# Centred output weights, norm scaling and tile casts on other engines, in a four-stage sandwich kernel

## The edit

Wo, w2T and W_ctx are centred along their output axis on the chip, once, by VectorE, so that the results of the three layers have mean zero. The scaling by 1/std and the residual addition are then one instruction without the mean. The normed copies for the experts and for the scan are made by ScalarE as `x * rstd + bias`, with the bias from a small VectorE instruction. The q projection reads xT itself; the upper half of each tile's split is cast by ScalarE and the lower is subtracted by GpSimd, both double buffered. The experts' input is split straight out of PSUM, upper part by ScalarE. The router's product goes behind the first expert. Turns for the scan go behind those of w_T. Slot 16 has two scan steps instead of four, so eight are late. In slot 16 the output copies come earlier in ScalarE's list.

```diff
+STEPS[NT] = STEPS[NT][:2]
 STEPS[NT + 1] = [STEPS[NT][-1] + 1, STEPS[NT][-1] + 2]
...
+            def tile_lower(t):
+                pool.wait_ge(xt_hi_ready, t + 1)
+                pool.tensor_tensor(xt_lo[:, t % 2], tile_T(t), xt_hi[:, t % 2].bitcast(F32),
+                                   ALU.subtract).then_inc(xt_split_ready, 1)
...
@@ tensor engine
-                if prepared is not None:
-                    scan_transposes(prepared)
                 if not first and not last:
                     bank_free(s, "wt0")
                     turn("wt0", w_T)
                     bank_free(s, "wt1")
                     turn("wt1", w_T)
+                if prepared is not None:
+                    scan_transposes(prepared)
...
-                if s in EXPERTS_AFTER:
-                    logits(EXPERTS_AFTER[s])
...
                     if i:
                         expert_out(g, i - 1)
+                    else:
+                        logits(g)
...
@@ scalar engine
-            def tile_input(s):
-                act.wait_ge(xT_ready, 1 if s < GT else NG)
-                act.activation(xt[s % 2], xT[:, s * P:(s + 1) * P], ACT.Copy).then_inc(xt_ready, 1)
+            def tile_upper(t):
+                act.wait_ge(xT_ready, 1 if t < GT else NG)
+                if t >= 2:
+                    act.wait_ge(filled[bank_of("v1")], USES[t - 2, "v1"])
+                act.activation(xt_hi[:, t % 2], tile_T(t), ACT.Copy).then_inc(xt_hi_ready, 1)
...
+            def row_normed(t):
+                act.wait_ge(c_bias_ready, t + 1)
...
+                act.activation(xn[:, t % (2 * GT), :], x[:, t, :], ACT.Identity, scale=c_rstd[:, 0:1],
+                               bias=c_bias[:, 0:1]).then_inc(xn_row_ready, 1)
+
+            def group_normed(g):
+                act.wait_ge(m_bias_ready, g + 1)
+                for k in range(GT):
+                    ins = act.activation(x_scan[:, k, :], x[:, GT * g + k, :], ACT.Identity, scale=m_rstd[:, k:k + 1],
+                                         bias=m_bias[:, k:k + 1])
+                ins.then_inc(x_scan_ready, 1)
...
@@ scalar engine, a slot
                 if prepared is not None:
-                    scan_input(prepared)
+                    group_normed(prepared)
+                if last:
+                    copy("o0", o_T[:, 0:G])
+                    copy("o1", o_T[:, G:2 * G])
                 if not first and not last:
                     copy("wt0", w_tok[:, 0:G])
                     copy("wt1", w_tok[:, G:2 * G])
+                if prepared is not None:
+                    scan_input(prepared)
...
                 behind(2)
+                if s >= 2:
+                    row_normed(s - 2)
                 if prepared is not None:
                     softplus_terms(prepared)
-                if not first:
+                if not first and not last:
                     copy("o0", o_T[:, 0:G])
                     copy("o1", o_T[:, G:2 * G])
...
             def expert_input(g):
                 act.wait_ge(moeT_filled, g + 1)
+                act.activation(xg_hi, bank[MISC][:], ACT.Copy).then_inc(xg_hi_ready, 1)
                 act.activation(group_T(g), bank[MISC][:], ACT.Copy).then_inc(moeT_ready, 1)
...
@@ vector engine
-                dve.tensor_scalar(a_val[:], y_sb[:, t % 2, :], a_mv[:, 0:1], a_rstd[:], ALU.subtract, ALU.mult)\
-                   .then_inc(a_scaled, 1)
-                dve.wait_ge(a_scaled, t + 1)
-                y_steps.mark(dve.tensor_tensor(row, row, a_val[:], ALU.add))
-                y_steps.wait()
+                dve.scalar_tensor_tensor(out=row, in0=y_sb[:, t % 2, :], scalar=a_rstd[:, 0:1], in1=row,
+                                         op0=ALU.mult, op1=ALU.add).then_inc(a_summed, 1)
+                dve.wait_ge(a_summed, t + 1)
...
-                dve.tensor_scalar(xn[:, t % (2 * GT), :], x[:, t, :], c_mv[:, 0:1], c_rstd[:],
-                                  ALU.subtract, ALU.mult).then_inc(xn_row_ready, 1)
+                dve.scalar_tensor_tensor(out=c_bias[:], in0=c_mv[:, 0:1], scalar=-1.0, in1=c_rstd[:],
+                                         op0=ALU.mult, op1=ALU.mult).then_inc(c_bias_ready, 1)
...
+            def centre(w, n):
+                mean = mean_row[:, 0:n]
+                centre_steps.mark(dve.tensor_reduce(mean, w, AX.X, ALU.add))
+                centre_steps.wait()
+                centre_steps.mark(dve.tensor_scalar(mean, mean, -1.0 / D, None, ALU.mult))
+                centre_steps.wait()
+                dve.tensor_tensor(w, w, mean.unsqueeze(2).to_broadcast([P, n, D]), ALU.add).then_inc(centred, 1)
...
             def split_x(g):
+                dve.wait_ge(xg_hi_ready, g + 1)
                 dve.wait_ge(moeT_ready, g + 1)
-                x_steps.mark(dve.tensor_copy(xg_hi, group_T(g)))
-                x_steps.wait()
-                dve.tensor_tensor(xg_lo, group_T(g), xg_hi.bitcast(F32), ALU.subtract).then_inc(x_split_ready, 1)
+                dve.tensor_tensor(xg_lo, bank[MISC][:], xg_hi.bitcast(F32), ALU.subtract).then_inc(x_split_ready, 1)
...
             def group_sum(g):
...
-                m_steps.mark(scaled([r_val[:, k, :] for k in range(GT)], moe_rows, r_mv, r_rstd))
-                m_steps.wait()
-                m_steps.mark(dve.tensor_tensor(rows, rows, r_val[:], ALU.add))
+                for k in range(GT):
+                    ins = dve.scalar_tensor_tensor(out=rows[:, k, :], in0=moe_rows[k], scalar=r_rstd[:, k:k + 1],
+                                                   in1=rows[:, k, :], op0=ALU.mult, op1=ALU.add)
+                m_steps.mark(ins)
...
             def group_end(g):
                 dve.wait_ge(m_rstd_ready, g + 1)
-                scaled([x_scan[:, k, :] for k in range(GT)], [x[:, GT * g + k, :] for k in range(GT)], m_mv, m_rstd)\
-                    .then_inc(x_scan_ready, 1)
+                dve.scalar_tensor_tensor(out=m_bias[:], in0=m_mv[:, :, 0], scalar=-1.0, in1=m_rstd[:],
+                                         op0=ALU.mult, op1=ALU.mult).then_inc(m_bias_ready, 1)
...
@@ vector engine, a slot
-                if s < NT - 1:
-                    dve.wait_ge(filled[bank_of("v1")], USES[s, "v1"])
-                    tile_split(s + 1)
+                if s in EXPERTS_AFTER:
+                    split_x(EXPERTS_AFTER[s])
...
+                if s == 0:
+                    dve.wait_ge(wo_in, 16)
+                    centre(Wo[:], NP)
+                elif s == 2:
+                    centre(w2T[:].rearrange("p e m d -> p (e m) d"), 2 * NE)
+                elif s == 3:
+                    dve.wait_ge(ssm_in, 16 * 8)
+                    centre(W_ctx[:].unsqueeze(1), 1)
```

More of the change, by code:

```diff
@@ L146, in sandwich @@
         y_sb = sb("y_sb", [P, 2, D])
-        a_val = sb("a_val", [P, D])
         a_stats, a_mv, a_var, a_rstd = sb("a_stats", [P, 6]), sb("a_mv", [P, 2]), sb("a_var", [P, 1]), sb("a_rstd", [P, 1])
-        c_stats, c_mv, c_var, c_rstd = sb("c_stats", [P, 6]), sb("c_mv", [P, 2]), sb("c_var", [P, 1]), sb("c_rstd", [P, 1])
+        c_stats, c_mv, c_var = sb("c_stats", [P, 6]), sb("c_mv", [P, 2]), sb("c_var", [P, 1])
+        c_rstd, c_bias = sb("c_rstd", [P, 1]), sb("c_bias", [P, 1])
         r_stats = sb("r_stats", [P, GT, 6])
@@ L160, in sandwich @@
         m_var = sb("m_var", [P, GT])
-        m_rstd = sb("m_rstd", [P, GT])
+        m_rstd, m_bias = sb("m_rstd", [P, GT]), sb("m_bias", [P, GT])
         Wq = sb("Wq", [P, H * DK])
         Wo = sb("Wo", [P, NP, D])
+        mean_row = sb("mean_row", [P, 2 * NE])
         Wk_hi, Wv_hi = [sb(n, [P, H * DK], F32R) for n in ("Wk_hi", "Wv_hi")]
-        xt_hi, xt_lo = sb("xt_hi", [P, P], F32R), sb("xt_lo", [P, P], F32R)
+        xt_hi, xt_lo = sb("xt_hi", [P, 2, P], F32R), sb("xt_lo", [P, 2, P], F32R)
         w2T = sb("w2T", [P, NE, 2, D])
@@ L225, in sandwich @@
         weights, weights_r = two_kinds("weights", 2 * H * DK + 4 * NE * HID)
-        arena, arena_r = two_kinds("arena", 15616)
+        arena, arena_r = two_kinds("arena", 15360)
         at = [0]
@@ L250, in sandwich @@
         q_alt = [part(4 * P) for _ in range(2)]
-        xt = [part(P) for _ in range(2)]
         S_sb, C_sb = [part(NP * DK) for _ in range(2)]
@@ L295, in dx_of, with tile_T @@
             return dx2[:, g % 2, :]
+        def tile_T(t):
+            return xT[:, t * P:(t + 1) * P]
         def group_T(g):
@@ L340, in sandwich @@
         drained = [sem(f"drained{b}") for b in range(RING)]
-        xt_ready = sem("xt_ready")
+        centre_step, centred = sem("centre_step"), sem("centred")
         kv_step, Wk_split_ready, Wv_split_ready = sem("kv_step"), sem("Wk_split_ready"), sem("Wv_split_ready")
-        xt_step, xt_split_ready = sem("xt_step"), sem("xt_split_ready")
+        xt_hi_ready, xt_split_ready = sem("xt_hi_ready"), sem("xt_split_ready")
         q_alt_in = [sem(f"q_alt_in{u}") for u in range(2)]
-        y_step, a_scaled = sem("y_step"), sem("a_scaled")
```

(58 more changed lines are left out.)

11 lines of the change are left out of this document (1 added, 10 removed).

## The program it belongs to

```python
x = x + _layernorm(hla(_layernorm(x), W_q, W_k, W_v, W_o))      # 16 heads of 64, second-order linear attention
x = x + _layernorm(moe(_layernorm(x), router_w, bias, w1, w3, w2, sw1, sw3, sw2))  # 8 experts, top 2 per token, 2 shared
x = x + _layernorm(scan(_layernorm(x), A_log, W_delta, W_B, W_C, gamma, beta, W_ctx, context_scale, W_imp))  # 16 states
x = x + _layernorm(ffn(_layernorm(x), Wr, W1, b1, W2, b2))      # 8 experts, 2 chosen from the mean token

def _layernorm(x, axis=-1, eps=1e-05):
    m = jnp.mean(x, axis=axis, keepdims=True)
    v = jnp.var(x, axis=axis, keepdims=True)
    return (x - m) / jnp.sqrt(v + eps)
```

## The kernel as it stood

| | kernel before |
|---|---|
| median of 3 runs | 780.61 us |
| the profiled execution | 778.07 us (its span 776.3 us) |
| TensorE matmuls busy | 642.4 us (83%) |
| VectorE busy | 508.1 us (65%) |
| ScalarE busy | 302.9 us (39%) |
| GpSimd busy | 299.7 us (39%) |
| 20 to 142 us | TensorE 118.79, VectorE 59.44 of 122 us |
| 142 to 292 us | TensorE 142.84, VectorE 96.86 of 150 us |
| 442 to 529 us | TensorE 78.39, VectorE 58.12 of 87 us |
| 529 to 549 us, the end of attention | TensorE 6.75, VectorE 14.36, GpSimd 17.25 of 20 us |
| 549 to 601 us, last expert group | TensorE 50.03 of 52 us |
| 601 to 659 us, late scan | TensorE 23.02, VectorE 52.49, GpSimd 45.34 of 58 us |
| 659 to 711 us, tail | TensorE 21.69, VectorE 30.49 of 52 us |
| 711 to 776 us, last layer | TensorE 52.72, VectorE 51.07 of 65 us |

### One profiled run, no edit

The page is one execution under the profiler, slowest core; times in us unless marked ns, Lnnn a source line. Parts: engine busy times, 40 slices in busy tenths (PEclk is TensorE's granted clock), DMA queues, the critical chain, the costliest instruction groups (busy, mean ns, idle before and its releaser), DMA issues. The chain is left out here.

```text
span 776.3 us, 16258 instructions
## 1 busy us (share of the span) xinstructions
PE 642.4 (83%) x6464; PEld 540.8 (70%) x6464; DVE 508.1 (65%) x1168; ACT 302.9 (39%) x586; POOL 299.7 (39%) x271
## 2 busy tenths in 40 slices
PE   4999998998999899979998996995699236544994
PEld 3889987897898788858987885884588001333773
DVE  6345554556467855767876658576555979576896
ACT  3443433233555522355554222552222233453451
POOL 2022221001367710156675003478400689231764
PEclk9999999999999999979999998997699559655998
DMA  9300000000344300033434000254400084001000
GB/s 323 98 16 16 15 16 1 1 1 15 87 124 112 109 28 1 2 79 89 124 101 106 1 1 31 76 116 114 160 1 1 4 277 155 0 1 55 1 27 28
DMA packets 34927, 48.77 MB, mean 63 GB/s; under 512 B 3746, under 2 KB 16420, under 8 KB 34468
## 3 DMA queue, kind: packets, MB, share of 16 engines
q1 hardware_dynamic: 34852, 47.73, 21.8%
HBM read 42.21 MB, written 1.31 MB: 56 GB/s over the span
## 5 line engine op out<-in xcount | busy, mean ns | idle before, releaser
L1177 ACT ACTIVATE arena<-bank 128x512 f32<-128x512 f32 x222 | 124.0, 594 | 109.2 <-PE bank L760 41.7
L1571 DVE TENSOR_TENSOR arena<-bank,arena 128x512 f32<-128x512 f32 x80 | 55.3, 692 | 69.9 <-ACT arena L1240 69.8
L1240 ACT ACTIVATE arena<-bank 128x512 f32<-128x512 f32 x80 | 47.8, 598 | 131.1 <-PE bank L972 131.1
L1591 DVE TENSOR_TENSOR arena<-bank,mask 128x512 f32<-128x512 f32 x128 | 79.4, 681 | 15.4 <-PE bank L817 14.5
L574 POOL TENSOR_TENSOR r_rstd<-r_var,neg_half 128x4 f32<-128x4 f32 x12 | 12.8, 1070 | 171.5 <-DVE r_var L1402 171.1
L951 PEld LDWEIGHTS bank<-w2T,arena 128*128 128x128 f32 x640 | 76.9, 191 | 2.8
L951 PE MATMUL bank<-w2T,arena 128*128 128x128 f32 x640 | 77.2, 275 | 0.0
L970 PE MATMUL bank<-arena_r,weights_r 128*128 128x512 f32 x160 | 68.7, 429 | 8.1 <-DVE arena_r L1491 5.1
L1139 ACT ACTIVATE bank<-delta,negA 128x512 f32<-128x512 f32 x64 | 43.9, 690 | 74.2 <-DVE hs L1467 39.8
L615 POOL TENSOR_TENSOR hc<-hs,bc_ring 128x512 f32<-128x512 f32 x39 | 49.9, 1280 | 58.6 <-DVE hs L1467 58.6
L1601 DVE TENSOR_TENSOR arena<-bank,arena 128x512 f32<-128x512 f32 x28 | 19.3, 690 | 73.6 <-PE bank L774 73.6
(11 more groups left out here) (196 smaller groups left out, 1391.9 us busy)
## 6 DMA issues: line engine op xcount, KB each, us to landing
bc_ring<-bc_rows SPq DMA_DIRECT2D x42, 512.0 KB, 4.9
arena<-bc_rows SPq DMA_DIRECT2D x22, 512.0 KB, 9.1
arena<-arena SPq DMA_DIRECT2D x32, 128.0 KB, 4.9
x<-x_dram SPq DMA_DIRECT2D x4, 256.0 KB, 7.4
weights<-w1T_dram SPq DMA_DIRECT2D x1, 1024.0 KB, 6.2
weights<-w3T_dram SPq DMA_DIRECT2D x1, 1024.0 KB, 8.5
w2T<-w2T_dram SPq DMA_DIRECT2D x1, 1024.0 KB, 10.7
arena<-W_dram SPq DMA_DIRECT2D x4, 256.0 KB, 3.0
```

The source lines that it names most:

```text
L1177: act.activation(dst, bank[bank_of(job)][:], ACT.Copy).then_inc(drained[bank_of(job)], 1)
L1240: act.activation(sil[:, m, :], bank[2 * m][:], ACT.Silu).then_inc(sil_ready, 1)
L1571: dve.tensor_tensor(hid[:, i % 2, m, :], bank[2 * m + 1][:], sil[:, m, :], ALU.mult)\
L1591: dve.tensor_tensor(dst, bank[bank_of(job)][:], mask[:], ALU.mult)\
```

## Forecast, written ahead of the run

The prediction took TensorE to bound the attention slots and expert groups. Its terms of 11, 5, 3, 2.5 and 1 us were summed as 22 us off 780.6 us, giving 758 us, range 749 to 770 us.

## Measured

New time over old: 0.9687, so faster.

The changed kernel takes 756.14 us (median of 4 runs, 755.98 to 758.03) against 781.0 us (779.39 to 782.58, 4 runs) for the kernel before: a ratio of 0.9687, with a 95% interval of 0.9662 to 0.9713, so 24.9 us less. Run again later, beside a kernel of the experiments, it took 757.75 us against 779.66 us: 0.9701 (0.9666 to 0.9736).

A forecast was written before the change was run, and what follows sets the result against it.

The forecast's parts named there:

- TensorE sets the time: Attention slots and expert groups: TensorE is busy for most of them, so work taken from VectorE saves only TensorE's waits.
- The way to end slower: Copies ahead of ScalarE's bank drains cost 21 us over 15 slots, late scan 5 us: 785 us; slower has chance 0.05.
- The group slots give 11 us back: k projections behind causal masks: scaled copy to ScalarE, fused scaling and addition, weighted-key transposes first; 11 of 16.7 us back.
- The experts' input gives 3 us: Four expert inputs lose the cast and half the subtraction; with the router's product behind the first expert, some 3 us.
- The last slot gives 5 us: Last attention slot, GpSimd busy 17.25 of 20 us: two scan steps leave, output copies earlier, row norm one pass less; 5 us.
- The two steps cost nothing late: Late scan: VectorE's lost 3.75 us copy about covers two added scan steps, GpSimd was idle for part; 1 us gained.
- The tail gives 2.5 us: Tail: an addition of 0.69 us dropped in each of four groups; 2.5 us.
- The rest gives nothing: Tile casts on ScalarE and GpSimd, and centring 29 blocks of weights once, run in TensorE's shadow: nothing gained.

The follow-up runs named there:

- a kernel of the experiments: The changed kernel with the split of each tile of 128 tokens (upper cast and lower subtraction) on VectorE again: 758.15 us, ratio 0.9702.

## Afterwards

### Why the prediction was right

The prediction said 758 us, and the kernel took 756.14 us. The main cause of the measured gain is that VectorE no longer makes the scaled copy of a group of four tiles ahead of the causal masks in the group slots. In two of the three group slots that copy took 4.9 us, the masks free the PSUM banks that the k projections wait for, and TensorE stood for 6.5 us. With the copy moved to ScalarE in the kernel before, and only the transposes for the scan and ScalarE's copy of them put later beside it, the time fell by 8.3 us (778.59 to 770.3 us), all of it in the stretches with the group slots (8.7 us in the traces). With the copy alone put back in the changed kernel, the time rose by 7.5 to 9.1 us (to 765.2 us), of which the traces show 6.5 us in the same stretches and 1.9 us behind them. That is a third of the 24.9 us, and more than any other part that was isolated.

Step by step:

- *TensorE sets the time, so VectorE's work is worth only the waits that it causes.* Right. VectorE lost 38.3 us of work and the span 20.0 us. With the casts of the 16 tiles back on VectorE the kernel took 758.15 us beside 757.75 us for the changed kernel. The way to end slower that the forecast feared, ScalarE's added copies holding TensorE by 1.4 us in each of 15 slots, did not come: slot 6 to 7 takes 20.74 us in both traces.
- *The group slots give 11 us back of a mask wait of 16.7 us.* Right in mechanism and nearly in size: the wait fell to 6.1 us, by 10.6 us. The moved copy, with the later transposes, brought it to 8.2 us and the other parts of the change took the rest. Three new waits for ScalarE's copy, 3.7 us together, took some back. Some came from the clock: behind the wait of 6.5 us the k matmuls ran at the lower clock, and behind the one of 2.1 us they did so in some executions only.
- *The experts' input gives 3 us.* With the entry put back alone the kernel took 760.42 us, 2.7 to 4.3 us more; in the trace two entries cost 1.9 to 2.1 us each, by a wait of 1.98 in place of 0.60 us and by matmuls at the lower clock behind it, less a wait of 0.9 us that the changed kernel has behind the router's product. The clock wasn't in the forecast. The last group's entry costs 0.7 us more than with the old way (52.72 against 52.04 us). The forecast's own terms, 0.63 and 0.6 us in each of four groups, add to 4.9 us; why it put 3 us is not said.
- *The last slot gives 5 us, by fewer scan steps, earlier output copies and a shorter row norm.* The size was right (4.75 us), the reasons only in part. With four steps back in the slot, early copies and short norm kept, the end of attention was 1.33 us longer than before the change. So without the two steps gone there is no gain; they are worth 6.1 us. With them gone, the output projection waited 1.28 in place of 4.03 us and took 2.02 in place of 3.75 us, while the wait for the row norm behind it, which the forecast meant to shorten, went only from 8.90 to 8.62 us.
- *The two steps cost nothing late, and the late scan even gains 1 us.* This step failed: it set the two steps against VectorE's copy of 3.75 us and took GpSimd's idle time to be enough for its part. The late scan grew from 60.03 to 62.34 us, and the two steps alone cost it 4.23 us. VectorE did lose its copy and began its first scan of the last group 1.07 us sooner; but GpSimd follows with two passes for each late step, and it started the last group's first product 4.25 us later. Before the change it had waited twice for 1.82 us ahead of that product, too little for four more passes, which stretch up to 1.8 us while VectorE works.
- *The tail gives 2.5 us.* It gave 3.06 us: 0.70 us of addition in each of four groups.
- *The rest gives nothing.* Nearly so. Centring w2T took two passes of 2.8 us on VectorE, and behind them TensorE waited 0.44 us once. In each of two slots a wait of 0.95 us for the row norm ahead of the experts' transposes is gone, and one of 0.91 us for masks at a state update, 3.7 us in all. That was not forecast, and no run isolates it.

The errors of the late scan (3.3 us too good) and of the smaller terms (too modest) cancelled. So the closeness of 758 to 756.14 us is in part luck. In the traces the stretches give 20.0 us; the medians differ by 24.9 us. The profiled execution before was 2.9 us under its median and the one after 1.9 us above; a start at the lower clock alone makes 2.4 us. Where the rest of that 4.9 us lies was not traced. The single shares aren't a sum: some parts, such as the fused additions outside the tail and the row norm on ScalarE, were never run alone.

### What to carry to other kernels

Where TensorE is fed by an engine that does other things between, look in that engine's list for what stands ahead of the instruction that frees the banks, and move that alone: 38 us of work left VectorE here, and one copy, of 4.9 us in two slots and 1.1 us in a third, was worth a third of the gain. Work moved to a later stretch must be weighed on every engine that takes part in it: two scan steps were light for VectorE and four passes for GpSimd. Waits of 2 us in a TensorE-bound stretch can cost about as much again: behind one of 1.98 us at the experts' entry twelve matmuls took 4.43 us in place of 2.83 us. They do not always: behind 2.07 us in a group slot one execution fell to the lower clock and another did not.

### What the runs showed of the hardware

- A VectorE instruction with one element per partition took 0.16 us while GpSimd was idle and up to 1.22 us while it ran a pass of 1.27 us; the 128x128 scaling took 0.33 to 1.30 us in the same way. So four short instructions between GpSimd's passes cost 4.86 us, and one tiny instruction 1.15 us: their number counted, not their size. The Trainium skill (SBUF — State Buffer, "Who interferes with whom") says that a VectorE instruction with two SBUF inputs contends with a GpSimd instruction that reads SBUF, and that one in a two-port mode and a GpSimd instruction block one another for a whole instruction; the traces agree that the two contend, and that the delay is about one pass of GpSimd. GpSimd's 128x512 passes, 1.26 us undisturbed, took 1.6 to 1.8 us while VectorE ran its drives and scans.
- A subtraction of 128x512 with both inputs in SBUF took 1.63 us beside passes of GpSimd and 0.69 us while GpSimd was idle; with one input in PSUM it took 0.69 us beside a pass of 1.28 us too.
- A wait of 0.78 us at the start was followed by the higher clock in one execution and by the lower in another, with the same instructions up to there: 2.4 us at the next landmark, as large as several parts of this change. Behind a wait of 2.07 us for masks in the second group slot the next k matmul took 0.50 us in one execution of the changed kernel and 0.80 us in another.
- Where TensorE waited 4.03 us for copies, the output projection behind it took 3.75 us; behind a wait of 1.28 us the same sixteen matmuls took 2.02 us.
